# A decoder layer with a sorted mixture of experts: 14 instead of 12 tiles computed for all experts, a reordered rank chain, and all sorted rows kept on the chip

## The chip, the cores and the metric

The kernel runs on one core of one Trainium2 chip. The metric is the device time of one execution in microseconds; a kernel's time is the median of its runs. The profile is of one further execution.

## The reference

The input is 128 sequences of 64 tokens of 128 features (8192 tokens). The layer is

```
x = x + attention(layernorm(x))          # 16 heads of 8
x = x + cross_attention(layernorm(x), context, mask)
x = x + ffn(layernorm(x))

ffn: probs = softmax(xt @ Wg)            # 8 experts
     each expert selects its cap = 8192 / 8 = 1024 tokens of highest probability (ties: lowest index first)
     tok2exp = of the experts that selected the token, the one with the highest prob;
               of all experts, if none selected it
     out = weight * gelu(xt @ W1[e]) @ W2[e],   e = tok2exp, weight = probs[token, e]
```

A token thus goes to one expert, with W1[e] of 128x256 and W2[e] of 256x128.

## The kernel before, in words

The two attentions take the first 749 us of the span and are not touched. They leave the rows of all 64 tiles of 128 tokens in SBUF (`m.rows`, each row with its mean, inverse deviation, weight and index, `ROW` = 132 numbers) and the router's logits (`m.lg`). All that the change edits is in `routing_and_experts`. Each engine has its own program there, in the order in which it is written, and semaphores join them.

1. **Probabilities.** VectorE and ACT make the softmax (L1387 to L1392). SP and ACT, four moves each, lay the probabilities out so that each expert has 16 partitions (`move_probs`, L1146). SP then loads w1 and w2 (L1182, L1183).
2. **Threshold search.** In 15 rounds (L1418 on) VectorE and ACT count how many probabilities of each expert pass three candidate thresholds, TensorE sums the counts over partitions (`count`), VectorE compares with 1024 and GpSimd accumulates the digits of the threshold. `low`, `high`, `digits` are parts of the probabilities' bits. TensorE does half products of the dense work between the rounds (`half_product`).
3. **Rank chain.** VectorE finds who is above the threshold (`above`), how many places are left for ties (`want`), the rank of each tie (`tie`, `tierow`, `base`, `rank`), the chosen expert of each token (`key`, `best`, `hit`, `taken`) as a one-hot (`hot`, `hotb`), and, with two products of `hotb` by TensorE (L1289, L1290; their sums in `ps_w` and `ps_s`), each token's place in an order sorted by expert (`upto`, `within`, `slots`). Nearly each instruction waits for the one before (`then`).
4. **Scatter.** GpSimd writes the rows of the sorted tiles to DRAM in that order, a tile of 128 rows per indirect DMA (L1218). There are `SORTED` = 64 - 12 = 52 such tiles; each expert's part is padded to whole tiles, so the loop below has `NT` = 52 + 7 = 59.
5. **Dense tiles.** The last 12 tiles are not sorted: all 8 experts are computed for them, in `DENSE` = 3 groups of 4 tiles (`UT`), 512 tokens each. A first product (`first_products`, L1251) is half of W1[e] times a group, into one of two PSUM banks; ACT's Gelu takes it to `hd` (12 places, `HELD`). A second product (`second_product`, L1259) is W2[e] for the group, into one of two further banks; VectorE adds it, weighted by the one-hot's gate, to `od` (L1516). TensorE's order: 14 half products in the search (7 first products), then one or a few between the products of the rank chain, 22 of the 48 in all ahead of the `hotb` products, two behind them, and then 24 second products, each but the last 12 followed by two first products. SP stores each finished group (L1187).
6. **Expert loop.** When all rows are scattered, SP reads them back two tiles at a time into a ring of 12 places (`row`, L1193); a load waits until the scatter of the results that used its place is done. Per tile: VectorE normalises (L1524), TensorE transposes (L1305), multiplies by W1 (L1316), transposes again (L1322) and multiplies by W2 (L1310), with ACT's copy and Gelu and VectorE's copy (L1537) between; VectorE adds the result to the row (L1531, `orow`, 12 places), and GpSimd scatters it to the output by the row's index (L1223).

SP's program waits in this order, which matters below:

```
            for g in range(DENSE):
                sp.wait_ge(dense_added, E * UT * (g + 1))
                sp.dma_start(rows_of(out, UNITS - DENSE + g), od[:, g, :, :]).then_inc(dense_stored, 16)
            sp.wait_ge(scattered, 16 * SORTED)
            for n in range(0, NT, 2):
```

Of the kernel before, what the change touches and what calls it, by code (L numbers as in the profile page):

```python
# [28 lines left out]
DENSE = 3  # L29
HELD = E + 4  # L30
SORTED = TILES - UT * DENSE
# [10 lines left out]
IN_SEARCH = (ROUNDS - 1) // 2  # L42
PAIRS = B // 2
# [1000 lines left out]
def routing_and_experts(nc, a, m, out):  # L1044


    with ExitStack() as stack:
# [12 lines left out]
        pair_loaded = [s.sem(f"pair_loaded{i}") for i in range(RING // 2)]  # L1060
# [4 lines left out]
        ps_n = banks[1]  # L1065
        ps_w, ps_s = (banks[i][:, 0:E * SORTED].rearrange("p (e t) -> p e t", e=E) for i in (2, 3))
# [6 lines left out]
        row = s.sb("row", [P, RING, ROW])  # L1073
# [26 lines left out]
        hot = s.sb("hot", [P, E, TILES])  # L1100
        hotb = s.sb("hotb", [P, E, SORTED], BF16)
        carry = s.sb("carry", [P, E, SORTED])
        upto = s.sb("upto", [P, E, SORTED])
        xd = s.sb("xd", [P, DENSE, UT, D])
        xtd = s.sb("xtd", [P, DENSE, UT * P])
        hd = s.sb("hd", [P, HELD, 2, UT * P])
        od = s.sb("od", [P, DENSE, UT, D])
        gates = s.sb("dense_gates", [P, E, DENSE * UT])
        tb = [banks[i][:, :] for i in (4, 6, 7)]
        hb = [banks[i][:, :] for i in (4, 5)]  # L1110
        yb = [banks[i][:, :].rearrange("p (q n) -> p q n", q=UT) for i in (6, 7)]
        used = s.sb("used", [P, E])
# [39 lines left out]
        def bases_at(i):  # L1152

            return i + 1 + len([j for j in range(i) if needs_base(j)])
# [9 lines left out]
        def h_taken(n):  # L1164

            return 1 + 2 * n + 2 if n < IN_SEARCH else DENSE + IN_SEARCH + n + 1

# [6 lines left out]
        def _(sp):  # L1174
# [52 lines left out]

        @block.tensor
        def _(pe):
            pe.wait_ge(tables, 16 * 4)  # L1230

            def count(i):
                if i:
# [411 lines left out]
```

## Time and profile before

| | |
|---|---|
| median of 3 runs | 987.77 us (987.02 to 990.07) |
| the profiled execution | 986.08 us |
| its span, first to last instruction | 984.1 us |
| mean granted TensorE clock | 0.939 of full |
| busy in the span: TensorE, VectorE, ACT, GpSimd | 89%, 72%, 51%, 40% |

In the rows below a time stands in us from the start of the span, then a duration in us. PE is TensorE's products, PEld its weight loads, DVE VectorE, ACT ScalarE, POOL GpSimd; SPq and ACTq are the engines' issues of DMAs. "x26" is a number of merged instructions; a product of float32 operands leaves two records. In brackets stands the idle time of the engine before, and what ended it.

### The profile page before, as it was taken

Reading aid. Unit: us, or ns where it says so; the run is one execution under the profiler, and the core shown is the slowest. Engines: PE = TensorE matmul, PEld = TensorE weight load, DVE = VectorE, ACT = ScalarE, POOL = GpSimd, SP = SyncE. Lnnn points to the kernel's source line nnn. Section 1 sums busy time; section 2 is a strip of 40 time slices with the busy share of each in tenths; the row PEclk is TensorE's granted clock in tenths of the full one; section 3 lists DMA queues with packets and bytes.
Section 4 is the critical chain, followed back from the end, with each engine's and each line's share of the span. In section 5 each row is a group of like instructions: output and inputs, shape, how many; then the busy total and the mean of one; then the engine's idle time right before and its main releaser. Section 6 shows DMA issues by size and latency. Waiting matters only on the chain. (4 is left out here: it accounts for less than half of the span.)

```text
span 984.1 us, 21627 instructions
## 1 busy us (share of the span) xinstructions
PE 873.9 (89%) x7074; PEld 649.6 (66%) x7105; DVE 705.5 (72%) x1614; ACT 504.8 (51%) x962; POOL 390.4 (40%) x648
## 2 busy tenths in 40 slices
PE   4999999999999877899999999999963689978993
PEld 2667777776777655577777777777752336777883
DVE  4788888887888763688888878888835685355772
ACT  3655556555665334556666666656531653303441
POOL 5321123112220053466555444453311205774774
PEclk9999999999999988799999999999985579998997
DMA  5700000000000056100001000000002001122330
GB/s 134 179 23 12 11 11 11 21 11 11 11 0 1 1 104 102 43 23 12 23 28 37 21 21 21 21 11 1 1 1 90 13 0 34 64 77 79 105 101 24
DMA packets 45512, 36.77 MB, mean 37 GB/s; under 512 B 6774, under 2 KB 38907, under 8 KB 45200
## 3 DMA queue, kind: packets, MB, share of 16 engines
q1 hardware_dynamic: 41040, 28.86, 11.5%
q0 software_dynamic: 3552, 6.93, 2.1%
q8 instruction: 32, 0.52, 0.2%
q10 hardware_dynamic: 864, 0.26, 0.1%
q14 instruction: 24, 0.20, 0.1%
HBM read 19.88 MB, written 12.15 MB: 33 GB/s over the span
## 5 line engine op out<-in xcount | busy, mean ns | idle before, releaser
L929 DVE TENSOR_REDUCE self_mx<-self_sc 128x16 f32<-128x1024 f32 x64 | 78.3, 1224 | 30.6 <-PE self_sc L512 30.1
L820 ACT ACTIVATE cross_pts<-cross_pt 128x512 f32<-128x512 f32 x128 | 69.0, 589 | 48.9 <-PE cross_pt L527 48.8
L381 POOL TENSOR_SCALAR kx<-self_kt,gmask,bkg 128x512 f32<-128x512 f32 x32 | 24.3, 768 | 172.3 <-ACT self_kt L772 172.3
L820 ACT ACTIVATE self_pts<-self_pt 128x512 f32<-128x512 f32 x128 | 68.9, 590 | 42.8 <-PE self_pt L527 42.4
L929 DVE TENSOR_REDUCE cross_mx<-cross_sc 128x16 f32<-128x1024 f32 x64 | 78.4, 1224 | 12.2 <-PE cross_sc L512 8.3
L936 DVE TENSOR_TENSOR self_sh<-self_sc,self_mx 128x1024 f32<-128x1024 f32 x64 | 78.3, 1224 | 6.8
L936 DVE TENSOR_TENSOR cross_sh<-cross_sc,cross_mx 128x1024 f32<-128x1024 f32 x64 | 78.2, 1222 | 4.7
L527 PEld LDWEIGHTS cross_pt<-consts,cross_sh 128*128 128x128 f32 x512 | 58.0, 143 | 22.8 <-issue 22.8
L527 PE MATMUL cross_pt<-consts,cross_sh 128*128 128x128 f32 x512 | 68.0, 276 | 4.6 <-DVE cross_c L957 3.1
L757 ACT ACTIVATE qx<-cross_job,bqs 32x512 f32<-32x512 f32 x62 | 42.1, 679 | 57.7 <-PE cross_job L587 56.6
L1223 POOL DMA_INDIRECT out_dram<-orow,row x59 | 58.1, 985 | 29.2 <-DVE orow L1531 18.5
L562 PE MATMUL cross_pv<-cross_pts,vb 128*36 128x128 f32 x1024 | 69.4, 278 | 0.0
L562 PE MATMUL self_pv<-self_pts,vb 128*36 128x128 f32 x1024 | 68.5, 276 | 0.1
L527 PE MATMUL self_pt<-consts,self_sh 128*128 128x128 f32 x512 | 67.0, 274 | 1.7 <-DVE ctx L957 1.4
L527 PEld LDWEIGHTS self_pt<-consts,self_sh 128*128 128x128 f32 x512 | 57.5, 141 | 16.7 <-issue 16.7
L512 PE MATMUL cross_sc<-kx,qx 64*128 64x256 f32 x512 | 66.8, 381 | 0.0
L1218 POOL DMA_INDIRECT sorted_rows<-rows,slots x52 | 50.1, 964 | 41.6 <-DVE slots L1500 26.1
L512 PE MATMUL self_sc<-kx,qx 64*128 64x256 f32 x512 | 65.9, 377 | 0.0
L757 ACT ACTIVATE qx<-self_job,bqs 32x512 f32<-32x512 f32 x64 | 43.5, 679 | 31.5 <-PE self_job L587 30.3
L562 PEld LDWEIGHTS cross_pv<-cross_pts,vb 128*36 128x36 f32 x1024 | 52.1, 114 | 10.9 <-issue 10.6
L562 PEld LDWEIGHTS self_pv<-self_pts,vb 128*36 128x36 f32 x1024 | 51.6, 113 | 10.9 <-issue 10.5
L365 POOL TENSOR_SCALAR cross_veps<-cross_moments 128x4 f32<-128x4 f32 x31 | 7.3, 235 | 124.5 <-DVE cross_moments L866 110.1
(286 smaller groups left out, 2049.0 us busy)
## 6 DMA issues: line engine op xcount, KB each, us to landing
self_xin<-x_tiles_dram SPq DMA_DIRECT2D x16, 256.0 KB, 2.6
cross_xin<-x_rows_dram SPq DMA_DIRECT2D x16, 256.0 KB, 2.8
ctxt<-ctx SPq DMA_DIRECT2D x62, 64.0 KB, 2.4
sorted_rows<-pad SPq DMA_DIRECT2D x1, 3894.0 KB, 19.3
row<-sorted_rows SPq DMA_DIRECT2D x29, 132.0 KB
cross_ct<-ctx_turned_dram SPq DMA_DIRECT2D x11, 256.0 KB, 2.6
w<-w_dram SPq DMA_DIRECT2D x2, 1024.0 KB, 6.1
early<-ctx_turned_dram SPq DMA_DIRECT2D x5, 256.0 KB, 6.3
```

The source lines that it names most:

```text
L365: nc.gpsimd.tensor_scalar(veps[:, :], moments[:, :, 1], EPS, None, ALU.add).then_inc(step, 1)
L381: nc.gpsimd.tensor_scalar(m.kx[:, fu, :, g, :], keys_of(f).rearrange("p (b k) -> p b k", b=UB), m.gmask[:, g:g + 1], m.bkg[:, n_att, g:g + ...
L512: last = nc.tensor.matmul(sc[c % 2][:, jj, :, b, :], m.qx[r, u, 2 * c + b, :, :], m.kx[r, u, 2 * c + b, :, :], start=False, stop=(b == 1))
L527: last = nc.tensor.transpose(pt[:, jj, g, :], sh[:, c % 2, G * jj + g, :], m.ident[:, :])
L562: last = nc.tensor.matmul(pv[64 * jj:64 * jj + 4 * OW, g, :], m.vb[:, u, c, 2 * g + jj, :, :, :].rearrange("p b c w -> p (b c w)"), pts[:, ...
L757: nc.scalar.activation(m.qx[r, fu, :, c % 2, :], job[r, :].rearrange("p (b q) -> p b q", b=UB), ACT.Identity, bias=m.bqs[r, n_att:n_att + ...
L820: nc.scalar.activation(pts[:, c % 2, jj, :, :], pt[:, jj, :, :], ACT.Exp).then_inc(exp_ready, 1)
L929: nc.vector.tensor_reduce(mx[:, c % 2, :], scores_of(c), AX.X, ALU.max).then_inc(max_ready, 1)
L936: nc.vector.tensor_tensor(sh[:, c % 2, :, :].rearrange("p h (b k) -> p (h b) k", b=2), scores_of(c), mx[:, c % 2, :].unsqueeze(2).broadcas ...
L1218: nc.gpsimd.indirect_dma_start(m.sorted, bass.IndirectOffsetOnAxis(ap=slots[:, t:t + 1], axis=0), m.rows[:, t // UT, t % UT, :], None).the ...
L1223: nc.gpsimd.indirect_dma_start(out, bass.IndirectOffsetOnAxis(ap=row[:, c, INDEX:ROW].bitcast(I32), axis=0), orow[:, c, :], None, bounds_c ...
```

## The change

It does four things.

- **14 dense tiles.** `DENSE` now counts tiles. `GROUPS` is three groups of 4 tiles and a last one of 2 (tiles 50 and 51): `[(2, 4), (6, 4), (10, 4), (0, 2)]`. So there are 50 sorted tiles and `NT` = 57 steps of the loop.
- **Early w1.** w1 is loaded with the tables, ahead of the probabilities' moves; all waits for the tables now wait for five. w2 is waited for at the first second product. VectorE's memsets are moved to GpSimd's beginning.
- **Rank chain.** The tie sums come first and `above` and its count behind them; `want` is made where it is used, from a bank of its own. `hotb` is written without a float32 `hot` before it. The two `hotb` products change places, `notbefore` (minus one where a token does not come before) takes the place of `beforeb`, and `usedi` is kept in rows, not tiles. TensorE runs the first products of group 0 alone ahead of the `hotb` products (to `2 * E`), those up to `2 * HELD` behind them.
- **All rows kept.** `row` has a place for each of the 57 tiles and lies in the memory of `hd`. SP loads it in six pieces of 2, 4, 8, 15, 15 and 13 tiles that wait for nothing but the dense groups' adds and the row scatters.

Sizes, groups and the memory of the rows:

```diff
-DENSE = 3
+DENSE = 14
 HELD = E + 4
-SORTED = TILES - UT * DENSE
+SORTED = TILES - DENSE
+GROUPS = [(n, UT) for n in range(DENSE % UT, DENSE, UT)] + [(0, DENSE % UT)][:DENSE % UT]
...
+CHUNKS = (0, 2, 6, 14, 29, 44, NT)
...
+        row = hd[:, :, :, :].rearrange("p e f n -> p (e f n)")[:, 0:NT * ROW].rearrange("p (t n) -> p t n", n=ROW)
...
+        tb = [banks[i][:, :] for i in (4, 6, 7, 2)]
```

New helpers:

```diff
+        def added(n):
+
+            return sum(GROUPS[k // E][1] for k in range(n))
...
+        def tokens(g):
+
+            first, size = GROUPS[g]
+            return slice(P * first, P * first + P * size)
...
+        def row_of(d):
+
+            return m.rows[:, (SORTED + d) // UT, (SORTED + d) % UT, :]
```

SP:

```diff
+            sp.dma_start(w1[:, :, :], a["w1"]).then_inc(tables, 16)
+
             sp.wait_ge(probs_done, 1)
             move_probs(sp, range(0, E, 2))
-            sp.dma_start(w1[:, :, :], a["w1"]).then_inc(w_loaded, 16)
             sp.dma_start(w2[:, :, :, :], a["w2"]).then_inc(w_loaded, 16)
-            sp.wait_ge(tables, 16 * 4)
-            for g in range(DENSE):
-                sp.wait_ge(dense_added, E * UT * (g + 1))
-                sp.dma_start(rows_of(out, UNITS - DENSE + g), od[:, g, :, :]).then_inc(dense_stored, 16)
+            sp.wait_ge(tables, 16 * 5)
+            for g, (first, size) in enumerate(GROUPS):
+                sp.wait_ge(dense_added, added(E * (g + 1)))
+                at = (SORTED + first) % UT
+                sp.dma_start(rows_of(out, (SORTED + first) // UT)[:, at:at + size, :], od[:, first:first + size, :]).then_inc(dense_stored, 16)
             sp.wait_ge(scattered, 16 * SORTED)
-            for n in range(0, NT, 2):
-                c, tiles = n % RING, min(2, NT - n)
-                for i in range(c, c + tiles):
-                    wait(sp, out_scattered[i], 16 * (n // RING))
-                sp.dma_start(row[:, c:c + tiles, :], m.sorted[P * n:P * (n + tiles), :].rearrange("(t p) n -> p t n", p=P))\
-                    .then_inc(pair_loaded[c // 2], 16)
-            sp.wait_ge(dense_stored, 16 * DENSE)
+            for i in range(len(CHUNKS) - 1):
+                chunk = slice(CHUNKS[i], CHUNKS[i + 1])
+                sp.dma_start(row[:, chunk, :], m.sorted[P * chunk.start:P * chunk.stop, :].rearrange("(t p) n -> p t n", p=P))\
+                    .then_inc(rows_loaded[i], 16)
+            sp.wait_ge(dense_stored, 16 * len(GROUPS))
```

GpSimd's beginning, and the same place on VectorE:

```diff
-            pool.wait_ge(tables, 16 * 4)
+            nc.gpsimd.memset(carry[:, :, :], 1.0).then_inc(bases_found, 1)
+            nc.gpsimd.memset(carryu[:, :, :], 1.0).then_inc(bases_found, 1)
+            nc.gpsimd.memset(carryt[:, :, :], 1.0).then_inc(bases_found, 1)
+            pool.wait_ge(bases_found, 3)
+            nc.gpsimd.memset(carry[:, :, 0:1], 0.0).then_inc(bases_found, 1)
+            nc.gpsimd.memset(carryu[:, :, 0:1], 0.0).then_inc(bases_found, 1)
+            nc.gpsimd.memset(carryt[:, :, 0:1], 0.0).then_inc(bases_found, 1)
+            nc.gpsimd.memset(ones8[:, :], 1.0).then_inc(bases_found, 1)
+            nc.gpsimd.memset(key[:, :, :], -1.0).then_inc(bases_found, 1)
+            pool.wait_ge(tables, 16 * 5)
...
-            for ones_but_first in (carry, carryu, carryt):
-                then(nc.vector.memset(ones_but_first[:, :, :], 1.0))
-                then(nc.vector.memset(ones_but_first[:, :, 0:1], 0.0))
-            then(nc.vector.memset(ones8[:, :], 1.0))
-            then(nc.vector.memset(key[:, :, :], -1.0))
-            dve.wait_ge(tables, 16 * 4)
+            dve.wait_ge(tables, 16 * 5)
+            then(nc.vector.tensor_tensor(notbefore[:, :], m.beforeb[:, :], m.onesb[:, :], ALU.subtract))
```

TensorE:

```diff
                     pe.wait_ge(dense_taken, h_taken(max(n - 2, IN_SEARCH - 1)))
-                    nc.tensor.matmul(hb[n % 2], w1[:, e, P * f:P * f + P], xtd[:, n // (2 * E), :], start=True, stop=True).then_inc(dense_made, 1)
+                    g = n // (2 * E)
+                    nc.tensor.matmul(hb[n % 2][:, 0:P * GROUPS[g][1]], w1[:, e, P * f:P * f + P], xtd[:, tokens(g)], start=True, stop=True).then_inc(dense_made, 1)
 
             def second_product(n):
                 g, e = n // E, n % E
+                if n == 0:
+                    pe.wait_ge(w_loaded, 16)
                 pe.wait_ge(dense_taken, h_taken(2 * n + 1))
-                wait(pe, dense_added, UT * (n - 1))
-                for q in range(UT):
+                wait(pe, dense_added, added(n - 1))
+                for q in range(GROUPS[g][1]):
                     for f in range(2):
                         last = nc.tensor.matmul(yb[n % 2][:, q, :], hd[:, n % HELD, f, P * q:P * q + P], w2[:, e, f, :], start=(f == 0), stop=(f == 1))
                 last.then_inc(dense_y, 1)
...
-            pe.wait_ge(prepared, DENSE + 5)
-            pe.wait_ge(w_loaded, 32)
+            pe.wait_ge(prepared, len(GROUPS) + 5)
             pe.wait_ge(dense_taken, 1)
...
             pe.wait_ge(thr_done, 1)
             nc.tensor.transpose(ps_n[:, 0:P], thr_rows[:, :], m.ident[:, :]).then_inc(thr_back, 1)
-            first_products(range(IN_SEARCH, IN_SEARCH + 1))
             pe.wait_ge(counts_ready, ROUNDS + 1)
-            nc.tensor.matmul(ps_c[:, 0, 0:E], m.ones[:, :], cnt[:, :], start=True, stop=True).then_inc(counted, 1)
-            first_products(range(IN_SEARCH + 1, IN_SEARCH + 2))
-
-            pe.wait_ge(counts_ready, ROUNDS + 2)
             rows = tierow[:, :, :].rearrange("p e h -> p (e h)")
             nc.tensor.matmul(ps_c[:, 0, :], m.beforeb[:, :], rows, start=True, stop=True)
             nc.tensor.matmul(ps_c[:, 1, :], m.onesb[:, :], rows, start=True, stop=True).then_inc(counted, 1)
-            first_products(range(IN_SEARCH + 2, 2 * HELD - 2))
+            pe.wait_ge(counts_ready, ROUNDS + 2)
+            nc.tensor.matmul(ps_above[:, 0:E], m.ones[:, :], cnt[:, :], start=True, stop=True).then_inc(counted, 1)
+            first_products(range(IN_SEARCH, 2 * E))
 
             pe.wait_ge(hot_ready, 1)
-            nc.tensor.matmul(ps_w[:, :, :], m.beforeb[:, :], hotb[:, :, :], start=True, stop=True).then_inc(counted_hot, 1)
-            nc.tensor.matmul(ps_s[:, :, :], m.onesb[:, :], hotb[:, :, :], start=True, stop=True).then_inc(counted_hot, 1)
-
-            first_products(range(2 * HELD - 2, 2 * HELD))
-            for n in range(E * DENSE):
+            nc.tensor.matmul(ps_s[:, :, :], m.onesb[:, :], hotb[:, :, 0:SORTED], start=True, stop=True).then_inc(counted_hot, 1)
+            nc.tensor.matmul(ps_w[:, :, :], notbefore[:, :], hotb[:, :, 0:SORTED], start=True, stop=True).then_inc(counted_hot, 1)
+
+            first_products(range(2 * E, 2 * HELD))
+            for n in range(E * len(GROUPS)):
                 second_product(n)
-                first_products(range(2 * (n + HELD), min(2 * (n + HELD + 1), 2 * E * DENSE)))
+                first_products(range(2 * (n + HELD), min(2 * (n + HELD + 1), 2 * E * len(GROUPS))))
```

VectorE's rank chain:

```diff
-            then(nc.vector.tensor_tensor(above[:, :, :], pr[:, :, :], per_expert(thr), ALU.is_gt))
-            nc.vector.tensor_reduce(cnt[:, :], above[:, :, :], AX.X, ALU.add).then_inc(counts_ready, 1)
-            dve.wait_ge(counted, ROUNDS + 1)
-            then(nc.vector.tensor_scalar(want[:, :], ps_c[:, 0, 0:E], -1.0, float(CAP), ALU.mult, ALU.add))
             then(nc.vector.tensor_tensor(tie[:, :, :], pr[:, :, :], per_expert(thr), ALU.is_equal))
...
             nc.vector.tensor_copy(by_parity(tierow), base[:, :, :].rearrange("p e (j h) -> p e j h", j=2)).then_inc(counts_ready, 1)
-            dve.wait_ge(counted, ROUNDS + 2)
+            then(nc.vector.tensor_tensor(above[:, :, :], pr[:, :, :], per_expert(thr), ALU.is_gt))
+            nc.vector.tensor_reduce(cnt[:, :], above[:, :, :], AX.X, ALU.add).then_inc(counts_ready, 1)
+            dve.wait_ge(counted, ROUNDS + 1)
...
+            dve.wait_ge(counted, ROUNDS + 2)
+            then(nc.vector.tensor_scalar(want[:, :], ps_above[:, 0:E], -1.0, float(CAP), ALU.mult, ALU.add))
...
-            then(nc.vector.scalar_tensor_tensor(out=hot[:, :, :].rearrange("p e t -> p t e"), in0=taken[:, :, :], scalar=1.0,
-                                                in1=hit[:, :, :], op0=ALU.is_equal, op1=ALU.mult))
-            nc.vector.tensor_copy(hotb[:, :, :], hot[:, :, 0:SORTED]).then_inc(hot_ready, 1)
+            nc.vector.scalar_tensor_tensor(out=hotb[:, :, :].rearrange("p e t -> p t e"), in0=taken[:, :, :], scalar=1.0,
+                                           in1=hit[:, :, :], op0=ALU.is_equal, op1=ALU.mult).then_inc(hot_ready, 1)
             nc.vector.tensor_copy(m.rows[:, :, :, WEIGHT].rearrange("p u q -> p (u q)"), best[:, :]).then_inc(rows_done, 1)
 
-            dve.wait_ge(counted_hot, 2)
+            dve.wait_ge(counted_hot, 1)
             flat = lambda t: t[:, :, :].rearrange("p e t -> p (e t)")
             then(nc.vector.tensor_tensor_scan(flat(upto), flat(carry), flat(ps_s), 0.0, ALU.mult, ALU.add))
-            then(nc.vector.tensor_tensor(within[:, :, :], upto[:, :, :], ps_s[:, :, :], ALU.subtract))
-            then(nc.vector.tensor_tensor(within[:, :, :], within[:, :, :], ps_w[:, :, :], ALU.add))
-
             then(nc.vector.tensor_scalar(usedi[:, :], upto[:, :, SORTED - 1], float(P - 1), None, ALU.add))
-            then(nc.vector.tensor_scalar(usedi[:, :], usedi[:, :], 7, None, ALU.arith_shift_right))
-            then(nc.vector.tensor_copy(used[:, :], usedi[:, :]))
-            then(nc.vector.tensor_tensor_scan(ends[:, :], ones8[:, :], used[:, :], 0.0, ALU.mult, ALU.add))
-            then(nc.vector.tensor_tensor(starts[:, :], ends[:, :], used[:, :], ALU.subtract))
-            then(nc.vector.tensor_scalar(starts[:, :], starts[:, :], float(P), None, ALU.mult))
+            then(nc.vector.tensor_scalar(usedi[:, :], usedi[:, :], -P, None, ALU.bitwise_and))
+            then(nc.vector.tensor_tensor_scan(ends[:, :], ones8[:, :], usedi[:, :], 0.0, ALU.mult, ALU.add))
+            then(nc.vector.tensor_tensor(starts[:, :], ends[:, :], usedi[:, :], ALU.subtract))
+            dve.wait_ge(counted_hot, 2)
+            then(nc.vector.tensor_tensor(within[:, :, :], upto[:, :, :], ps_w[:, :, :], ALU.add))
             then(nc.vector.tensor_tensor(within[:, :, :], within[:, :, :], starts[:, :].unsqueeze(2).broadcast_to([P, E, SORTED]), ALU.add))
-            then(nc.vector.tensor_tensor(within[:, :, :], within[:, :, :], hot[:, :, 0:SORTED], ALU.mult))
+            then(nc.vector.tensor_tensor(within[:, :, :], within[:, :, :], hotb[:, :, 0:SORTED], ALU.mult))
```

VectorE's dense adds and the loop:

```diff
-            for n in range(E * DENSE):
-                g, e = n // E, n % E
+            then(nc.vector.tensor_tensor(gates[:, :, :], hotb[:, :, SORTED:], best[:, SORTED:].unsqueeze(1).broadcast_to([P, E, DENSE]), ALU.mult))
+            for n in range(E * len(GROUPS)):
+                e, (first, size) = n % E, GROUPS[n // E]
                 dve.wait_ge(dense_y, n + 1)
-                for q in range(UT):
+                for q in range(size):
                     if e:
-                        dve.wait_ge(dense_added, UT * (n - 1) + q + 1)
-                    so_far = od[:, g, q, :] if e else m.rows[:, UNITS - DENSE + g, q, 0:D]
-                    nc.vector.scalar_tensor_tensor(out=od[:, g, q, :], in0=yb[n % 2][:, q, :], scalar=gates[:, e, UT * g + q:UT * g + q + 1],
+                        dve.wait_ge(dense_added, added(n - 1) + q + 1)
+                    d = first + q
+                    so_far = od[:, d, :] if e else row_of(d)[:, 0:D]
+                    nc.vector.scalar_tensor_tensor(out=od[:, d, :], in0=yb[n % 2][:, q, :], scalar=gates[:, e, d:d + 1],
                                                    in1=so_far, op0=ALU.mult, op1=ALU.add).then_inc(dense_added, 1)
...
-                    c = n % RING
-                    dve.wait_ge(pair_loaded[c // 2], 16 * (n // RING + 1))
+                    if n in CHUNKS:
+                        dve.wait_ge(rows_loaded[CHUNKS.index(n)], 16)
                     wait(dve, xt_ready, n - 1)
-                    nc.vector.tensor_scalar(xn[:, n % 2, :], row[:, c, 0:D], row[:, c, MEAN:MEAN + 1], row[:, c, RSTD:RSTD + 1],
```

## Rows read from the trace of the kernel before

**Rows 1.** The page's chain that ended last: share of the span by line.

```profile
POOL sorted_rows L1218 5%; POOL out_dram L1223 2%; DMA out_dram<-orow,row 1%; PE bank L1316 1%; DVE hitx L1419 1%; PE bank L1310 1%; DMA row<-sorted_rows 1%; DMA w<-w_dram 1%; DVE hitx L1421 1%; PE bank L1322 1%; PE bank L1305 0%; DVE e_xn L1524 0%; PE bank L1237 0%; SPq L1146 0%; PE bank L1239 0%
```

**Rows 2.** Chain of waits, in order of time: start us, us, what held it.

```profile
757.11 7.04 DMA w<-w_dram
...
914.08 0.45 PE bank L1310 x4
...
915.29 0.45 PE bank L1310 x4
```

**Rows 3.** Timeline, start of the routing: start, us, engine, line, operation, [idle before <-releaser].

```profile
750.69 0.43 SPq L1178 DMA_DIRECT2D levels<-threshold_levels_dram  x1
...
753.70 3.14 DVE L1397 TENSOR_SCALAR xd<-rows 128x128 f32<-128x128 f32 x12
...
753.88 2.86 ACTq L1146 DMA_DIRECT2D prx<-pr  x4
...
759.54 0.23 DVE L1407 CAST sameh<-same 128x128 f16<-128x128 f32 x1
...
759.95 0.42 DVE L1413 TENSOR_SCALAR digits<-prx 128x512 int32<-128x512 int32 x1
...
762.14 0.08 DVE L1421 DVE_READ_ACCUMULATOR hitx<-high,levels 128x1 f16 x1
```

**Rows 4.** Timeline of GpSimd and SP, both scatters and the first row load.

```profile
820.18 1.25 POOL L1218 DMA_INDIRECT sorted_rows<-rows,slots  x1 [26.08 <-DVE slots L1500]
...
884.87 0.96 POOL L1218 DMA_INDIRECT sorted_rows<-rows,slots  x1 [0.30 <-issue]
...
887.17 2.94 SPq L1193 DMA_DIRECT2D row<-sorted_rows  x6
...
896.48 0.99 POOL L1223 DMA_INDIRECT out_dram<-orow,row  x1 [10.65 <-DVE orow L1531]
...
939.92 0.98 POOL L1223 DMA_INDIRECT out_dram<-orow,row  x1 [0.87 <-DVE orow L1531]
...
972.19 0.98 POOL L1223 DMA_INDIRECT out_dram<-orow,row  x1 [0.30 <-issue]
```

**Rows 5.** Timeline, dense work: TensorE's products and VectorE's last adds.

```profile
795.08 1.92 PE L1251 MATMUL bank<-xtd,w 128*128 128x512 f32 x2
...
799.69 11.96 PE L1251 MATMUL bank<-xtd,w 128*128 128x512 f32 x26
...
814.82 1.95 PE L1259 MATMUL bank<-w,hd 128*128 128x128 f32 x16
...
857.32 21.60 PE L1259 MATMUL bank<-w,hd 128*128 128x128 f32 x192
...
878.96 1.13 DVE L1516 SCALAR_TENSOR_TENSOR od<-bank,dense_gates,od 128x128 f32<-128x128 f32 x4 [0.66 <-PE bank L1259]
```

**Rows 6.** Stretches: us; busy PE, PEld, DVE, ACT, POOL; granted clock; DMA.

```profile
798.00:799.00 1.00, 1.00 (x2) 0.00 (x0) 0.97 (x2) 0.00 (x0) 0.00 (x0) 0.81 0.00 0
...
822.00:857.00 35.00, 34.78 (x200) 25.49 (x201) 12.36 (x45) 11.68 (x20) 26.55 (x28) 1.00 0.19 63
...
883.00:884.00 1.00, 0.00 (x0) 0.00 (x0) 0.00 (x0) 0.00 (x0) 0.69 (x2) 0.85 0.17 59
```

**Rows 7.** DMA issues: count, KB each, median us from issue to landing.

```profile
w<-w_dram SPq DMA_DIRECT2D x2, 1024.0 KB, 6.1
...
prx<-pr ACTq DMA_DIRECT2D x4, 32.0 KB, 2.2
```

**Rows 8.** Timeline, rank chain.

```profile
795.53 0.69 DVE L1446 TENSOR_TENSOR above<-pr,thr 128x512 f32<-128x512 f32 x1
...
799.89 0.42 DVE L1460 TENSOR_TENSOR_SCAN base<-carryu,bank 128x128 f32<-128x128 f32 x1 [0.38 <-PE bank L1285]
...
812.30 0.38 DVE L1482 CAST hotb<-hot 128x416 bf16<-128x416 f32 x1
...
812.74 0.35 PE L1289 MATMUL bank<-hotb,beforeb 128*128 128x416 bf16 x1 [1.09 <-DVE hotb L1482]
```

More of the change, by code:

```diff
@@ L1059, in routing_and_experts @@
         y_ready, o_ready = s.sem("e_y_ready"), s.sem("e_o_ready")
-        pair_loaded = [s.sem(f"pair_loaded{i}") for i in range(RING // 2)]
+        rows_loaded = [s.sem(f"rows_loaded{i}") for i in range(len(CHUNKS) - 1)]
         dense_made, dense_taken, dense_y, dense_added, dense_stored = (s.sem("dense_" + n) for n in ("made", "taken", "y", "added", "stored"))
@@ L1152, in bases_at @@
         def bases_at(i):
-            return i + 1 + len([j for j in range(i) if needs_base(j)])
+            return 8 + i + 1 + len([j for j in range(i) if needs_base(j)])
         def searched(i):
@@ L1229, in _ @@
         def _(pe):
-            pe.wait_ge(tables, 16 * 4)
+            pe.wait_ge(tables, 16 * 5)
             def count(i):
@@ L1260, in second_product @@
                 last.then_inc(dense_y, 1)
-            for g in range(DENSE):
+            for g, (first, size) in enumerate(GROUPS):
                 pe.wait_ge(prepared, g + 1)
-                for q in range(UT):
-                    last = nc.tensor.transpose(tb[g][:, P * q:P * q + P], xd[:, g, q, :], m.ident[:, :])
+                for q in range(size):
+                    last = nc.tensor.transpose(tb[g][:, P * q:P * q + P], xd[:, first + q, :], m.ident[:, :])
                 last.then_inc(dense_made, 1)
-            pe.wait_ge(prepared, DENSE + 5)
-            pe.wait_ge(w_loaded, 32)
+            pe.wait_ge(prepared, len(GROUPS) + 5)
             pe.wait_ge(dense_taken, 1)
@@ L1332, in _ @@
             move_probs(act, range(1, E, 2))
-            act.wait_ge(tables, 16 * 4)
+            act.wait_ge(tables, 16 * 5)
             nc.scalar.activation(hita[:, -1:], levels[:, 0, 0:1], ACT.Gelu)
@@ L1392, in _ @@
             nc.vector.tensor_tensor(pr[:, :, :].rearrange("p e t -> p t e"), lg[:, :, :], wide(red[:, :]), ALU.mult).then_inc(probs_done, 1)
-            for g in range(DENSE):
-                for q in range(UT):
-                    rows = m.rows[:, UNITS - DENSE + g, q, :]
-                    last = nc.vector.tensor_scalar(xd[:, g, q, :], rows[:, 0:D], rows[:, MEAN:MEAN + 1], rows[:, RSTD:RSTD + 1],
+            for first, size in GROUPS:
+                for d in range(first, first + size):
+                    rows = row_of(d)
+                    last = nc.vector.tensor_scalar(xd[:, d, :], rows[:, 0:D], rows[:, MEAN:MEAN + 1], rows[:, RSTD:RSTD + 1],
                                                    ALU.subtract, ALU.mult)
                 last.then_inc(prepared, 1)
-            for ones_but_first in (carry, carryu, carryt):
-                then(nc.vector.memset(ones_but_first[:, :, :], 1.0))
-                then(nc.vector.memset(ones_but_first[:, :, 0:1], 0.0))
-            then(nc.vector.memset(ones8[:, :], 1.0))
-            then(nc.vector.memset(key[:, :, :], -1.0))
-            dve.wait_ge(tables, 16 * 4)
+            dve.wait_ge(tables, 16 * 5)
+            then(nc.vector.tensor_tensor(notbefore[:, :], m.beforeb[:, :], m.onesb[:, :], ALU.subtract))
             nc.vector.tensor_copy(sameh[:, :], same[:, :]).then_inc(prepared, 1)
@@ L1530, in _ @@
                     wait(dve, out_scattered[at], 16 * (i // RING))
-                    nc.vector.scalar_tensor_tensor(out=orow[:, at, :], in0=py[i % 2], scalar=row[:, at, WEIGHT:WEIGHT + 1],
-                                                   in1=row[:, at, 0:D], op0=ALU.mult, op1=ALU.add).then_inc(o_ready, 1)
+                    nc.vector.scalar_tensor_tensor(out=orow[:, at, :], in0=py[i % 2], scalar=row[:, i, WEIGHT:WEIGHT + 1],
+                                                   in1=row[:, i, 0:D], op0=ALU.mult, op1=ALU.add).then_inc(o_ready, 1)
                 i = n - 3
```

47 lines of the change are left out of this document (23 added, 24 removed).

## The prediction

> **What bounds the kernel now.** I read the page's chain first: its two largest lines are GpSimd's two scatters, of the rows into expert order (L1218) and of the results (L1223) [rows 1]. Everything that the change touches lies behind 749 us, so the timeline of that stretch comes next. It has four stages, each with its own limit. (a) Start of the threshold search: VectorE's first count is done at 762.22 (762.14 + 0.08), but TensorE may not begin before both weight loads have landed at 757.11 + 7.04 = 764.15 [rows 2, 3]. (b) Rank chain: VectorE instructions one after another up to the slots. (c) From 820.18 GpSimd issues 52 scatters, the last at 884.87, and SP can issue the first row load at 887.17 [rows 4]. Beside it TensorE does the 12 dense tiles; VectorE's last dense add ends at 878.96 + 1.13 = 880.09 [rows 5]. So the scatters end last, 7.1 us behind the dense work. But TensorE is no idle bystander: it is busy 34.78 of the 35 us from 822 to 857 [rows 6]. (d) The expert loop: GpSimd scatters a tile every (972.19 - 939.92) / 25 = 1.29 us, while TensorE's step is 1.21 us [rows 2, 4]. GpSimd sets that pace; 59 tiles take 972.19 - 896.48 = 75.7 us from first to last.
>
> **The change, part by part.**
>
> *Search start.* w1 moves ahead of the probabilities, w2 is waited for only at the first second product, and VectorE's memsets go to GpSimd, which stands idle there. VectorE: 12 normalisations take 3.14 us from 753.70; 14 take 3.66, to 757.36. One added 128x128 instruction (nearest row: the cast of 0.23) makes 757.6; from that cast to `digits` it is 0.41, so 758.0 [rows 3]. `digits` must also have the moved probabilities: ACT's last of four issues starts some 0.6 before 756.74 and lands 2.2 later, 758.3 to 758.4 [rows 3, 7]. From 759.95 that is 1.55 earlier. Hits follow 2.27 after `digits` (759.95 to 762.22), and the wait for weights from there to 764.15 is gone: first count at 760.7 instead of 764.2. Value **-3.5**; ends -1.5 (w1 in the way, below) and -3.7.
> The five tables now include w1, and TensorE, ACT, VectorE and GpSimd all wait for them. w1 is issued at 750.69 + 0.43, about 751.1; a weight load takes 6.1 in the median [rows 3, 7], so about 757.2, before VectorE and ACT ask. The two tiles more to transpose are covered by the time up to 760.
> Here the Trainium skill has a rule against the change: "GPSIMD Engine Reference", section Specifications, says that GpSimd's SBUF interfaces are shared with VectorE and contend with instructions that have two SBUF inputs; its memsets would run beside the softmax. No row here shows the two together; by the rule the sum could be worse by at most the 2.7 us that the memsets held VectorE (756.84 to 759.54 [rows 3]), an estimate; without it it stays as it is.
>
> *Rank chain up to `hotb`.* Before, 795.53 to the scan at 799.89 holds `above`, its count, a wait for TensorE, `want`, `tie`, a reduce, a cast and a second wait [rows 8]. After, five VectorE instructions run through: four of 0.69 to 0.72 and the cast of 0.2, some 3.1 us, and TensorE's rank products lie beside `above` and its count. The scan comes 1.3 earlier; `want`, on eight columns, returns later: +0.2. The cast of `hot` (0.38 and its step) goes: -0.4. Value **-1.5** (ends -1.2 and -1.7).
> Between `hotb` and the slots three instructions go (one of about 0.6 and two small ones) and the scan waits for one product instead of two: -1.3, but on the scatters' side alone.
>
> *Scatters.* 50 instead of 52, at (884.87 - 820.18) / 51 = 1.268: -2.5 [rows 4]. With the above, they would allow the first row load at 887.17 - 3.5 - 1.5 - 1.3 - 2.5 = 878.4.
>
> *Dense work, 14 tiles.* This is the disputed term; I count TensorE from the start of the `hotb` products. Before: two first products, then 12 rounds of a second product with two first products ((857.32 - 814.82) / 12 = 3.54 each), then 12 second products alone (21.60 / 12 = 1.80) [rows 5]. After:
> - Eight first products instead of two stand between `hotb` and the first second product, since only those of the first group run ahead of it. Ahead of `hotb` they ran 13 in 11.96, 0.92 each [rows 5]; six more: +5.5.
> - The 12 full rounds stay.
> - Eight of the 12 bare second products now carry first products of the two-tile group. Two of 512 columns cost 3.54 - 1.80 = 1.74; two of 256 half of it, 0.87: 8 x 0.87 = +7.0.
> - Eight second products of two tiles at half of 1.80: +7.2. At the change of size one waits for four adds (1.13 against 0.90): +0.3. The last adds are two instead of four: -0.4.
> Sum **+19.6**. Nothing covers it: TensorE was full there. Ends: 18 (no waits at all) and 21 (each of the eight short rounds waiting 0.2 for its adds).
> The dense work then ends at 880.1 - 5.0 + 19.6 = 894.7. SP stores the last group (about 0.4) and issues the row load at **895.1**, 7.9 later than the 887.17 of before, and 16.7 behind the scatters. SP passes the wait for the scatters at once; queued behind its wait for the adds stand all row loads, and for those wait VectorE and the whole loop.
>
> *Loop.* From the row load to the first scatter it was 896.48 - 887.17 = 9.3 [rows 4]. The store ahead in SP's queue may add 0.3; TensorE has stood idle for some 4 us instead of 11, and its clock, which had fallen 5 us after its last work at 878.9 (granted 0.85 of full at 883 to 884) [rows 6], may still be at the upper level: together **-0.3** (ends +0.6 and -1). 57 tiles: 56 x 1.29 = 72.2 instead of 75.7, since the row ring is gone and with it the stalls, as the 0.87 of idle time before 939.92 [rows 4]: **-3.5**. More is not in it: the ring stopped VectorE, but GpSimd worked off a backlog. Six large loads instead of 30 lengthen no issue of GpSimd's; the 12 result buffers give 15 us of room for slower landings (end: -2.5). The 11 us behind the last scatter stay.
>
> *Sum.* -3.5 - 1.5 + 19.6 - 6.7 (the 7.1 that the dense work had to spare, less SP's 0.4) - 0.3 - 3.5 = **+4.1**. On the profiled execution (span 984.1, 986.08 in all) that is 988.2 and 990.2. The median of the runs lies 1.7 above that execution, 987.77; with 4.1 on it: **991.9 us**. What a measurement can tell from no change is 0.3%, 3.0 us.
>
> **The rivals.**
> 1. *The scatters still end last* (the other side). If the two tiles more fitted beneath them, the row load would come at 878.4, 8.8 early, and the loop 3.5 shorter: -12.3, 975.5 us. It decides from the dense work adding under 2.9 us. For it: the spare 7.1, and DVE and ACT are half empty there. Against: TensorE's 99% in [rows 6]; the product count can't be had for 2.9. Chance 0.07.
> 2. *The same end, the savings weighing more*: the short rounds overlap better (18), the search starts 3.7 earlier, the fill is 1 shorter. About +1.5 to +2.5: 989.8. Chance 0.14.
> 3. *The clock falls before the dense work.* The first products now begin after the rank products and only nine run before `hotb`; TensorE idles for some 2 us. Were the clock to fall there, it would take as long to rise as after the search, when TensorE began its dense products at 795.08 and was granted 0.81 in the stretch from 798 to 799 [rows 5, 6]: 4 us at half speed, 2 us lost: +6, 993.8. Against it: the fall in [rows 6] came after 5 us of rest. Chance 0.12.
> 4. *w1 holds up the probabilities.* If SP's four moves land only behind w1 (751.1 + 6.1 to 7.0 [rows 2, 7], and 2.2 for themselves), `digits` stands at 759.4 to 760.3, and the search start gains 1.7 to 2.5: +5.1 to +5.9, 993.3. For it: both are SP's. Against: w1 was slow in the median beside w2, and goes alone now. Chance 0.10. The Trainium skill, "DMA: Bandwidth & Descriptors", section Queues, rings and completion order, has descriptors of one issuer consumed in ring order on each DMA engine, which is this rival; no row of before shows a load ahead of the moves.
>
> **How the numbers follow.** The likeliest (0.57) is the sum; its own range is 989.5 to 994. About 0.12 of it lies within 0.3% (below 990.7), the rest above. Faster: rival 1 and a tail of rival 2, 0.09. Same: 0.12 of rival 2 and 0.14 of the likeliest with its doubtful edge, 0.26. Slower: 0.65. The range reaches from rival 2 to rival 3 with the upper ends of the terms, 988 to 996.
>
> **What would show it.** In the changed profile: first count near 760.7; `hotb` products near 807.7; the last dense add near 894.7, with GpSimd's last row scatter some 16 us before, and TensorE without a gap between; the first row load waiting for VectorE's adds, not for the scatter; GpSimd's result scatters 1.29 apart without a gap, 57 of them. The forecast is wrong if the row load waits for the scatters, if the dense work adds much less than 18, or if the loop's pace differs from 1.29.

## The result, and the profile after

The changed kernel takes 996.77 us in the median of 5 runs (994.83 to 998.47), the kernel before 988.32 (987.02 to 990.84): ratio 1.0087, 95% interval 1.0072 to 1.0101. The forecast of 991.9 had the sign and about half of the size; the time lies 0.8 above its range of 988 to 996.

The same marks in both profiled executions, in us (spans 984.1 and 993.0). Each line runs from the mark of the line above to its own:

| stretch | before | after | difference | forecast |
|---|---|---|---|---|
| start to the softmax's first reduce | 749.41 | 752.11 | +2.70 | 0 |
| to the first count product | 14.86 | 11.90 | -2.96 | -3.5 |
| to the copy of the threshold (15 rounds) | 31.06 | 31.06 | 0 | 0 |
| to the first product of `hotb` | 17.41 | 17.00 | -0.41 | -1.5 |
| to the first row load | 74.43 | 87.33 | +12.90 | +12.9 |
| to the first result scatter | 9.31 | 9.79 | +0.48 | -0.3 |
| to the last result scatter | 75.71 | 72.17 | -3.54 | -3.5 |
| to the end | 11.91 | 11.64 | -0.27 | 0 |
| the routing (all but the first line) | 234.69 | 240.89 | +6.20 | +4.1 |

The page's chain of the changed kernel: GpSimd's row scatters, which led it [rows 1], are gone from it, and the two lines of dense products lead.

```profile
PE bank L1286 5%; PE bank L1276 3%; PE bank L1339 3%; PE bank L1333 3%; PE bank L1345 1%; DVE hitx L1439 1%; PE bank L1328 1%; DVE hitx L1441 1%; POOL out_dram L1247 1%; DMA prx<-pr 0%; PE bank L1261 0%; DVE hotb L1500 0%; PE bank L1263 0%; DMA hd<-sorted_rows 0%; DVE candx L1457 0%
```

Its chain of waits, in order of time (start, us, what), through the dense work:

```profile
812.59 7.16 PE bank L1276 x16
819.75 1.78 PE bank L1286 x16
...
863.57 0.87 PE bank L1276 x4
864.44 1.78 PE bank L1286 x16
...
882.99 7.16 PE bank L1286 x64
890.17 1.14 DVE od L1533 x4
891.44 6.92 PE bank L1286 x56
898.38 0.62 DVE od L1533 x2
```

These are eight first products (7.16), 12 full rounds of (861.78 - 819.75) / 12 = 3.50 (at 861.78 the first short round begins), 8 short rounds of 1.78 + 0.87, four bare second products and the first of two tiles, the wait for four adds (1.14), and the other seven second products of two tiles. GpSimd and SP beside it answer to [rows 4]:

```profile
818.10 1.25 POOL L1242 DMA_INDIRECT sorted_rows<-rows,slots  x1 [24.25 <-DVE slots L1516]
...
880.24 0.96 POOL L1242 DMA_INDIRECT sorted_rows<-rows,slots  x1 [0.30 <-issue]
...
899.40 8.63 SPq L1208 DMA_DIRECT2D hd<-sorted_rows  x6
...
909.19 0.99 POOL L1247 DMA_INDIRECT out_dram<-orow,hd  x1 [27.98 <-DVE orow L1548]
...
981.36 0.98 POOL L1247 DMA_INDIRECT out_dram<-orow,hd  x1 [0.30 <-issue]
```

The last row scatter ends at 881.20, 17.8 before the last add (898.99); SP's row load follows that add by 0.41. The stretches (columns as in [rows 6]):

```profile
798.00:799.00 1.00, 0.69 (x3) 0.69 (x4) 0.93 (x4) 0.00 (x0) 0.00 (x0) 0.50 0.00 0
822.00:857.00 35.00, 35.00 (x201) 25.45 (x200) 11.31 (x41) 11.94 (x20) 26.59 (x28) 1.00 0.19 63
...
900.00:901.00 1.00, 0.00 (x0) 0.00 (x0) 0.00 (x0) 0.00 (x0) 0.00 (x0) 0.66 0.64 138
901.00:902.00 1.00, 0.00 (x0) 0.00 (x0) 0.28 (x2) 0.00 (x0) 0.00 (x0) 0.50 0.98 249
...
905.00:907.00 2.00, 2.00 (x8) 1.49 (x7) 0.68 (x2) 0.69 (x3) 0.00 (x0) 0.50 1.21 303
```

TensorE is full in the dense work, with its clock at the upper level (2.4 GHz). The clock is at the lower one (1.2) both at 798 and in most of the fill, the stretch from the row load to the first result scatter.

The start of the search and the rank chain, where the forecast missed, in the timeline (answering to [rows 3] and [rows 8]):

```profile
752.58 0.52 POOL L1216 MEMSET carryt<- 128x512 f32 x1
...
752.83 0.69 DVE L1412 TENSOR_TENSOR lg<-lg,red 128x512 f32<-128x512 f32 x1
...
753.87 0.43 SPq L1195 DMA_DIRECT2D w<-w_dram  x1
...
756.57 2.55 SPq L1148 DMA_DIRECT2D prx<-pr  x4
...
760.20 3.25 PE L1292 MATMUL bank<-consts,xd 128*128 128x128 f32 x14 [8.64 <-DMA w<-w_dram]
...
761.66 0.43 DVE L1433 TENSOR_SCALAR digits<-prx 128x512 int32<-128x512 int32 x1 [0.70 <-DMA prx<-pr]
764.01 0.18 PE L1261 MATMUL bank<-cntx,sameh 128*128 128x2 f16 x1 [0.56 <-DVE hitx L1441]
...
798.18 0.41 DVE L1478 TENSOR_TENSOR_SCAN base<-carryu,bank 128x128 f32<-128x128 f32 x1
...
809.57 2.44 DVE L1500 SCALAR_TENSOR_TENSOR hotb<-taken,hit 128x512 bf16<-128x512 f32 x1
812.07 0.34 PE L1312 MATMUL bank<-hotb,onesb 128*128 128x400 bf16 x1 [2.18 <-DVE hotb L1500]
```

and the DMA issues, as in [rows 7]:

```profile
w<-w_dram SPq DMA_DIRECT2D x2, 1024.0 KB, 5.9
prx<-pr SPq DMA_DIRECT2D x4, 32.0 KB, 2.9
prx<-pr ACTq DMA_DIRECT2D x4, 32.0 KB, 3.0
```

In the kernel before, the one-hot in the timeline and SP's moves among the DMA issues were:

```profile
811.22 1.05 DVE L1480 SCALAR_TENSOR_TENSOR hot<-taken,hit 128x512 f32<-128x512 f32 x1
```

```profile
prx<-pr SPq DMA_DIRECT2D x4, 32.0 KB, 2.0
```

`digits` waits 0.70 for moves that now land in 2.9 to 3.0 instead of 2.0 to 2.2; `hotb` takes 2.44 in one instruction, where `hot` took 1.05 and its cast 0.38.

### The profile page after: what moved, and what is told of

Read it like the earlier page. It is cut to its first block and busy times, and to the rows that moved or that the text cites. A ratio compares the mean times of both kernels' runs of the same rounds, so it can differ in the third digit from the quotient of the medians.

```text
span 993.0 us, 21749 instructions
## 1 busy us (share of the span) xinstructions
PE 886.3 (89%) x7185; PEld 661.9 (67%) x7185; DVE 706.1 (71%) x1615; ACT 509.7 (51%) x975; POOL 388.2 (39%) x652
## 5 line engine op out<-in xcount | busy, mean ns | idle before, releaser
L1247 POOL DMA_INDIRECT out_dram<-orow,hd x57 | 56.1, 984 | 45.1 <-DVE orow L1548 33.8
L1384 ACT ACTIVATE hd<-bank 128x512 f32<-128x512 f32 (+1 forms) x57 | 30.6, 537 | 58.3 <-PE bank L1276 57.9
```

The lines of the kernel that those rows point to most:

```text
L1247: nc.gpsimd.indirect_dma_start(out, bass.IndirectOffsetOnAxis(ap=row[:, n, INDEX:ROW].bitcast(I32), axis=0), orow[:, c, :], None, bounds_c ...
L1384: nc.scalar.activation(hd[:, n // 2 % HELD, n % 2, 0:width], hb[n % 2][:, 0:width], ACT.Gelu).then_inc(dense_taken, 1)
```

## The experiments

Times are medians of four to six runs (the second profile of before and the kernel with 13 tiles have one run each); a ratio is against the kernel before on the same chip, with its 95% interval. Stretches are read from the one profile of each kernel.

**The one-hot in float32, then a cast.** The direct bf16 write is undone.

```diff
-nc.vector.scalar_tensor_tensor(out=hotb[:, :, :].rearrange("p e t -> p t e"), ...).then_inc(hot_ready, 1)
+then(nc.vector.scalar_tensor_tensor(out=hot[:, :, :].rearrange("p e t -> p t e"), ...))
+nc.vector.tensor_copy(hotb[:, :, :], hot[:, :, 0:SORTED]).then_inc(hot_ready, 1)
```

> The changed kernel with the one-hot written in float32 (hot) and then cast, as before. In the profile after, the one instruction that writes hotb in bfloat16 took 2.44 us, where hot in float32 had taken 1.05 and the cast 0.38. Theory C (the narrow strided write is slow by itself): the two take 1.05 and 0.38 again, the hotb products come 1.0 earlier after the threshold (16.0 behind it instead of 17.0), and since the dense work, counted from those products, ends last, the whole is 1.0 faster. Theory D (it only waited for something, GpSimd's port or the like): hot takes 2.4 here too and the whole is 0.4 slower.

From the threshold to the first `hotb` product it is 16.02 instead of 17.00, the routing is 240.15; 995.92 us, 1.0075 [1.0056, 1.0093]. The timeline of that kernel:

```profile
807.28 1.04 DVE L1501 SCALAR_TENSOR_TENSOR hot<-taken,hit 128x512 f32<-128x512 f32 x1
808.35 0.37 DVE L1503 CAST hotb<-hot 128x400 bf16<-128x400 f32 x1
```

Two instructions of 1.41 replace one of 2.44, and nothing else in the chain moves: the element type of the strided output is the cause, and with it the stride in bytes, which changes along with it. In the medians (995.92 against 995.4 of the changed kernel on the same chip) 1.0 us is not told from the spread.

**The scratch memory laid out for 59 tiles again** (and filled so), and a second profile of the changed kernel as it is.

```diff
-sorted_rows = nc.dram_tensor("sorted_rows", (NT * P, ROW), ...)
+sorted_rows = nc.dram_tensor("sorted_rows", (59 * P, ROW), ...)
...
-m.tile_weights = m.sb("tile_weights", [P, NT], I32)
+m.tile_weights = m.sb("tile_weights", [P, 59], I32)
```

> The changed kernel with tile_weights of 59 columns, sorted_rows of 59 tiles and the pad written to all 59, so that memory and instructions of the attentions are those of the kernel before. Theory B (layout): the routing begins at 749.5, and the time is 2 to 3 us below that of the changed kernel. Theory A (scatter): no difference beyond 1 us between the medians, and the start lies where chance puts it.

> The changed kernel once more, unedited, for a second profile. In the two profiles so far the routing began at 749.4 (before) and 752.1 (after), although nothing ahead of it was edited: 2.7 of the 8.9 us between the spans. Theory A, scatter between executions: the routing begins anywhere between 749 and 752 here, and at the same place on average in the kernel before; from the routing's start to the end it is 240.9 us again (234.7 before). Theory B, the changed sizes (57 instead of 59 columns of tile_weights ahead of the attentions' memory, a smaller sorted_rows in DRAM) slow the attentions: it begins at 752 again, and the whole is 8.5 slower than before.

The layout gives 996.2 us, 1.0093 [1.0077, 1.0110], against 995.4, 1.0073 [1.0051, 1.0095] in the repetition: the layout is not the cause of the later start. The softmax starts at 750.38 here, at 751.83 in the repetition, and between 749.85 and 752.53 over all twelve profiles of the changed kernel and its variants. The kernel before was profiled again too:

> The kernel before, unedited, for a second profile of it. If scatter alone moves the start of the routing (749.4 to 752.5 in six profiles of five kernels, with either layout), it starts anywhere in 749 to 753 here too, while from there to the end it is 234.7 us within 0.5 again. If the start is always near 749.4 in this kernel, the change does slow the attentions by 1 to 2 us.

It starts at 750.81 (span 986.0, 988.07 us) with a routing of 235.19 against 234.69. So 1.4 of the 2.70 in the first line already lies between two profiles of one kernel, and the first profile of before was the earliest of all fourteen. The mean of the twelve, 751.3, is still 1.2 above the mean of these two; two profiles can't settle that.

**12 dense tiles**, all else as changed (`DENSE = 12`).

> The changed kernel with DENSE = 12, all else kept: three groups of four tiles, 52 sorted tiles, 59 steps. Theory E (dense work is last in the changed kernel and the two tiles alone make it so): the dense work loses 8 x 0.87 and 8 x 0.93 to end 72.5 behind the hotb products instead of 86.9; the scatters then end within 1 us of it, the first row load comes 73 behind those products instead of 87.3, the loop is 2.6 longer: 11.5 us less than the changed kernel, some 3 us less than before. Theory F (the loss comes from the other edits, the run-ahead of the first products above all): not under the kernel before.

984.46 us, 0.9953 [0.9937, 0.9968]: somewhat faster than before. Counted from the first `hotb` product the last add ends at 72.3 (14 tiles: 86.9; before: 67.35), the last row scatter at 71.9 (69.1; 73.09). The timeline:

```profile
886.61 0.96 POOL L1242 DMA_INDIRECT sorted_rows<-rows,slots  x1 [0.30 <-issue]
886.90 1.12 DVE L1533 SCALAR_TENSOR_TENSOR od<-bank,dense_gates,od 128x128 f32<-128x128 f32 x4 [0.66 <-PE bank L1286]
888.91 8.62 SPq L1208 DMA_DIRECT2D hd<-sorted_rows  x6
```

With 12 the two ends meet within 0.5. The rest of the change is thus worth about -4 us, and the two tiles cost about 11 (995.4 - 984.46). And this profile, the slowest execution of its six, has something else:

```profile
765.28 0.43 DVE L1433 TENSOR_SCALAR digits<-prx 128x512 int32<-128x512 int32 x1 [3.79 <-DMA prx<-pr]
```

`digits` stands 12.75 behind the first reduce instead of 9.55, held by one move that landed after 6.0 us.

**13 dense tiles** (`DENSE = 13`).

> The changed kernel with 13 dense tiles (last group of one tile). By the dense term (14 tiles end 86.9 us behind the first product of hotb, 12 end 72.3) the last add ends at 79 to 80.5 behind it; the scatters (51) end at about 70.5, so the dense work is still last, by 9; 58 result scatters take about 73.5. Routing stretch about 240.9 - 7.0 + 1.3 = 235.2. Rival (a threshold between 12 and 14 below which the cost is hidden): last add at about 73, as with 12, stretch 233 to 234.

The last add ends 80.8 behind the first `hotb` product (expected 79 to 80.5), the routing is 236.16 (235.2); one run, 989.7. From 12 to 13 tiles the last add moves by 8.5, from 13 to 14 by 6.15: the cost comes with each tile, and nothing hides it below 14.

**More first products ahead of `hotb`** (to place 22 instead of 16).

```diff
-first_products(range(IN_SEARCH, 2 * E))
+first_products(range(IN_SEARCH, 2 * HELD - 2))
...
-first_products(range(2 * E, 2 * HELD))
+first_products(range(2 * HELD - 2, 2 * HELD))
```

> The changed kernel with 22 first products ahead of the hotb products, as before, instead of 16 (and 2 behind instead of 8). Theory E (TensorE's own work from the end of the search on sets the end): only its idle 2.2 us ahead of the hotb products can be won; those products come 3.3 later (20.3 behind the threshold), the last dense add 81.5 behind them instead of 86.9, the row load 2.1 us earlier, the whole 2.1 us faster although all row scatters run 3.3 us later. Rival (the rank chain is what counts): 3.3 us slower.

The last add ends at 81.47 instead of 86.92, the `hotb` product comes 2.79 later (19.79 behind the threshold): TensorE, whose clock was at the lower level until about 806 (0.54 from 804 to 806), was still busy with first products when `hotb` was written. So the row load comes 2.7 earlier behind the threshold (expected 2.1). 994.73 us, 1.0068 [1.0055, 1.0082]; in its profile `digits` is late too (13.29).

**w2 held until the moves have landed.**

```diff
 move_probs(sp, range(0, E, 2))
+sp.wait_ge(probs_moved, 16 * E)
 sp.dma_start(w2[:, :, :, :], a["w2"]).then_inc(w_loaded, 16)
```

> The changed kernel with w2's load held back on SP until the moved probabilities have landed (w2 is wanted 50 us later). In one of five profiles with the early w1 a move took 6.0 us to land and VectorE's digits came 12.75 behind the start of the routing instead of 9.5. Theory G (a move that is late in some executions stands behind w2's packets): the digits come 9.5 or less in the profile, the slow executions (998) go, and the median falls by about 1 us. Theory H (w1 ahead is what delays them, or neither): digits at 9.5 or 12.7 as chance has it, median and spread as in the changed kernel (995.4 to 996.8, 992.6 to 998.7).

The moves still land in 3.2 to 4.1, `digits` stands at 10.27; 994.19 us (993.32 to 995.38), 1.0067 [1.0054, 1.0079]. So w2 is not what delays the moves in every execution. The spread of six runs is 2 us instead of 6 (992.64 to 998.67); eleven runs of the kernel before spread over 3.3 on the one chip and 3.9 on the other.

**w1 behind the moves too**, waited for at the first half product (w2 held as above).

```diff
-sp.dma_start(w1[:, :, :], a["w1"]).then_inc(tables, 16)
 sp.wait_ge(probs_done, 1)
 move_probs(sp, range(0, E, 2))
+sp.dma_start(w1[:, :, :], a["w1"]).then_inc(w1_loaded, 16)
+sp.wait_ge(probs_moved, 16 * E)
...
+if i == 0:
+    pe.wait_ge(w1_loaded, 16)
```

> The changed kernel, with w1 loaded behind the probabilities' moves again and waited for at the first half product alone, and w2 only when the eight moves have landed. Theory D (a weight load on its way beside the moves makes them land late): the eight moves land in 2.0 to 2.4 us as in the kernel before, VectorE waits for no move ahead of digits (0.70 in the changed kernel), digits stands at +8.8 to +9.0 us behind the first reduce instead of +9.55, the first count product at about +11.2, and the routing stretch is 0.6 to 0.7 shorter than 240.9; the price is that the first half product may wait about 1 us for w1, beside the search. Median 0.5 to 1.5 below the 996 of the changed kernel. Rival (the moves' landing time has nothing to do with the weights, it follows from their own number and place): landing stays at 2.6 to 3.5, digits at +9.5, median unchanged.

**Both weight loads ahead of the moves.**

```diff
 sp.dma_start(w1[:, :, :], a["w1"]).then_inc(tables, 16)
+sp.dma_start(w2[:, :, :, :], a["w2"]).then_inc(w_loaded, 16)
 sp.wait_ge(probs_done, 1)
 move_probs(sp, range(0, E, 2))
-sp.dma_start(w2[:, :, :, :], a["w2"]).then_inc(w_loaded, 16)
```

> The changed kernel, with w2 too issued ahead of the moves, right behind w1: the suspected cost doubled. Theory D: with twice the bytes ahead of them the moves of SP land 2 to 4 us later than in the changed kernel (median of the eight above 4, against 2.9), digits at +11 to +13.5 instead of +9.55 in each profile, routing stretch 243 to 245, median 2 to 4 us over the changed kernel. Rival (only a load issued right behind the moves delays them): nothing stands behind them here, so digits at +9.5 or sooner, and the median is that of the changed kernel or less.

DMA issues of the first of these two, then of the second, and `digits` of the second:

```profile
prx<-pr SPq DMA_DIRECT2D x4, 32.0 KB, 2.1
prx<-pr ACTq DMA_DIRECT2D x4, 32.0 KB, 2.2
```

```profile
prx<-pr SPq DMA_DIRECT2D x4, 32.0 KB, 5.9
prx<-pr ACTq DMA_DIRECT2D x4, 32.0 KB, 6.2
```

```profile
764.40 0.43 DVE L1433 TENSOR_SCALAR digits<-prx 128x512 int32<-128x512 int32 x1 [4.33 <-DMA prx<-pr]
```

Over the eight moves the median landing is 2.1 with no load ahead, 2.8 to 3.6 with one (nine profiles), 6.1 with two. With none, `digits` comes at 8.82 (the forecast's 758.4 is 8.99 behind the first reduce), but the second count stands behind a half product that waits for w1, and gives 0.66 back: the routing is 240.74; 994.11 us (993.43 to 995.24), 1.0057 [1.0044, 1.0071]. With two, the routing is 244.08; 997.76 us (996.34 to 998.14), 1.0091 [1.0076, 1.0107], the upper end of the changed kernel's own runs.

**The fastest: 12 tiles, the float32 one-hot, w2 held**; and the same with w1 behind the moves.

> DENSE = 12, the one-hot in float32 and cast, and w2 held back, all else as in the changed kernel. If the three effects add (dense 12 took 11 us off, the cast 1.0 off the path to the hotb products, w2 some 1 in the mean): 982.5, 6 us under the kernel before. If the scatters and the dense work, which now end within 1 us of each other, take the gain of the cast back: 983.5.

> The faster variant with 12 dense tiles and the float32 one-hot, w2 held until the moves have landed, now with w1 behind the moves too. Theory D: digits at +8.8 to +9.0 instead of +9.48, routing stretch about 228.2 instead of 228.8, median 0.5 to 1 below 982.2. Rival (the first half products, which now wait for w1, push the search): digits earlier but the threshold later, median 982 to 984.

982.22 us, 0.9946 [0.9932, 0.9961], and 982.48, 0.9939 [0.9925, 0.9953]: both beat both kernels, and w1's place makes no difference, since `digits` comes 0.73 earlier and the rounds take 0.95 longer (routing 228.81 and 228.87).

## Why the forecast was right in sign and short in size

Of the 4.9 us between 991.9 and 996.77, 0.55 is the kernel before: its median is 988.32 in these runs, and the forecast started from 987.77. Another 2.1 lie in stages of the profiled executions: the rank chain, the search start and the fill were mis-sized. The remaining 2.25 show in the medians alone.

**Dense work, right.** The step was the term of +19.6. From the first `hotb` product to the last add the difference is 86.92 - 67.35 = 19.57; the first products, the full rounds and the short rounds come at the forecast's durations within 0.1 apiece. The spare was 73.09 + 1.34 - 67.35 = 7.08 (1.34 from the last row scatter to the row load), and the row load waits for the adds. Rival 1, *the scatters still end last*, is out: they end 17.8 us before the last add. The runs with 12 and 13 tiles bear the mechanism out, and the loop's 1.29 a tile held. That the sum is right to a tenth is in part luck: against the run with 12 tiles the two tiles cost 14.6 (forecast 14.1) and the rest 5.0 (forecast 5.5), and the two misses cancel. The full rounds were 0.5 shorter in all, and the second products of two tiles, which wait for adds, longer.

**The clock before the dense work, without a price.** As rival 3 had it, the clock was down at 798 (0.50; before, 0.81), and the nine products ahead of `hotb` took 11.13 us, 1.24 each. But they ran beside VectorE's chain and were done at 809.9, and the clock was back at 1.00 before 812: it cost nothing.

**Rank chain, mis-sized, the largest miss between the profiles: -0.41 for -1.5.** Its pieces: threshold to scan 4.56 to 3.11, -1.45 (forecast -1.3); scan to one-hot +0.06 (+0.2); one-hot to product 1.52 to 2.50, +0.98. The forecast had -0.4 there: "The cast of `hot` (0.38 and its step) goes". It counted the cast that left and not that the instruction before it changed its output type; the float32 run shows the 1.0.

**Search start, mis-sized: -2.96 for -3.5.** The landing of 2.2 was taken from [rows 7], where no weight load runs ahead of the moves; now they landed in 2.9 to 3.0. This is rival 4, *w1 holds up the probabilities*, which had 0.10, but not in its form: there SP's four moves alone were late. Here SP's and ACT's are late alike, 2.9 and 3.0, then 5.9 and 6.2 with two loads. The Trainium skill, "DMA: Bandwidth & Descriptors", section Queues, rings and completion order, gives SP and ACT a ring each on the same 16 DMA engines. Order within SP's ring would spare ACT's moves, which the runs contradict; that the engines are shared would fit, but no run here shows where the moves wait. The forecast also had w1 landed "before VectorE and ACT ask" and left TensorE out: its 14 transposes waited for w1 until 760.20 and ended at 763.45, 0.6 before the first count product, so this cost nothing here.

**The fill, +0.48 for -0.3, and the loop.** The clock had fallen to 0.50 by 901, after TensorE's last product ended at 898.35, so the hope of a clock still up failed. But the same stretch is 9.31 and 10.34 in two profiles of the kernel before: too wide to charge to the change. The loop's -3.54 for -3.5 has luck in it too, for the second profile of before has hardly any stalls there (74.90 for 75.71; 58 steps of 1.29 are 74.8). Fill and loop together are 85.02 and 85.24 before and 81.96 after. With 12 tiles, and so 59 steps as before, they are 84.64 to 84.82 in three kernels: by these profiles keeping all rows on the chip is worth 0.2 to 0.6 us, and the rest of the gain is the two tiles fewer.

1.09 + 0.54 + 0.78 - 0.27 (the end) + 4.1 is the 6.2 measured.

**From 6.2 to 8.4.** Where the late moves are taken away or made regular, the difference of medians is close to that of the routings (against 234.9, the mean of the two profiles of before): both loads behind +5.7 and +5.8, w2 held +6.5 and +6.5, both ahead +9.4 and +9.1, and the two fastest kernels -5.4 and -6.1, -5.9 and -6.1. A later start of the softmax would show there as well, so it makes up some 0.7 at most. The changed kernel alone lies above its +6.0, by 0.9 and 2.5 in its two sets of runs, and spreads from the level of the first to that of the last. Of seven profiles with w1 ahead and w2 right behind the moves, two (12 tiles; more products ahead) show `digits` 3.2 and 3.7 late. So the rest is probably executions in which the moves land late. That is inferred for the changed kernel itself: both its own profiles are timely ones, and seven profiles don't give the share of late ones. Why a move lands late only in some executions stays open, as does the scatter of the start.

**GpSimd's memsets, right.** VectorE's `lg` with two inputs, beside `carryt`'s memset (752.58 to 753.10), took 0.69 as before. The Trainium skill's rule of shared interfaces ("GPSIMD Engine Reference", Specifications) cost nothing that these rows show.

## What to carry to other kernels

When work is moved under a cover, count the covering engine from the mark at which both sides start: here that gave the 19.6 us, and 12 tiles, where both ends meet, beat 14 by 11. When an instruction is merged into its neighbour, price the neighbour again in its new output type and stride. Take a DMA's landing time only with the transfers beside which it was measured: 2.2 us became 3.0 behind one load of 1 MB and 6.2 behind two. Look at what is in flight when a small transfer on the path goes out.

## What the hardware showed that was not expected

- The same 128x512 operation on VectorE, its output strided by the same number of elements, took 2.44 us in bf16 and 1.04 in float32; a cast of 400 columns to bf16 took 0.37.
- Eight moves of 32 KB landed in 2.1, 2.8 to 3.6 or 6.1 us (medians) behind none, one or two loads of 1 MB. Those that ACT issued were as late as SP's, although the loads were SP's.
- TensorE's clock fell to the lower level sooner in the fill after (0.50 by 901, last product ended at 898.35) than before (0.85 at 883 to 884, last product ended at 878.9).
